# Experts' first products made turned, masked by a choice spread over partitions by DMA, in a one-core attention and experts layer

**Profile.** How to read it: one execution, slowest core, us unless ns; L and a number is a source line. 1 busy time by engine, 2 the same in 40 slices (tenths; PEclk the granted TensorE clock), 3 DMA queues, 4 the chain that set the end, 5 groups by cost and what they waited for, 6 DMA issues and landing times.

```text
span 207.6 us, 3645 instructions
## 1 busy us (share of the span) xinstructions
PE 192.4 (93%) x1246; PEld 98.0 (47%) x1246; DVE 145.6 (70%) x439; ACT 109.2 (53%) x162; POOL 47.7 (23%) x80
## 2 busy tenths in 40 slices
PE   3995996979999999999999999999999999999982
PEld 1554865644455455543444334463454543354551
DVE  1787279899778997999777895786895954603232
ACT  2446343235533533457645884366554768686830
POOL 8113289050221084100121002200012100233220
PEclk9999999699999999999999999999999999999999
DMA  6898574350000065000000000000000000000112
GB/s 207 228 244 200 143 203 128 82 156 0 0 2 3 3 158 147 5 0 0 3 2 0 2 3 0 2 0 3 0 0 3 3 2 2 3 2 0 54 52 101
DMA packets 13908, 11.13 MB, mean 54 GB/s; under 512 B 3802, under 2 KB 13858, under 8 KB 13890
## 3 DMA queue, kind: packets, MB, share of 16 engines
q1 hardware_dynamic: 13890, 10.90, 19.4%
HBM read 3.42 MB, written 1.05 MB: 22 GB/s over the span
## 4 chain that ended last, share of the span: by engine, by line
PE 75%; DVE 15%; issue 4%; ACT 2%; DMA 2%; POOL 2%; POOLq 0%; DVEq 0%; ACTq 0%
PE bank L1092 17%; PE bank L978 16%; PE st L1071 15%; PE bank L847 7%; PE bank L961 6%; DVE masked L774 4%; PE st L847 4%; DVE pm L772 3%; PE bank L1056 3%; DMA x_sb<-in_L_attn_X 2%; PE bank L853 2%; PE bank L1018 2%; POOL xn_sb L478 1%; PE st L906 1%; PE bank L1010 1%
## 5 line engine op out<-in xcount | busy, mean ns | idle before, releaser
L630 ACT ACTIVATE prob<-st 128x1024 f32<-128x1024 f32 (+3 forms) x96 | 74.5, 810 | 45.1 <-PE st L1071 44.5
L774 DVE CUSTOM_DVE_ANT_0 masked<-bank,causal 128x128 bf16<-128x128 f32 (+3 forms) x128 | 59.8, 486 | 16.6 <-PE bank L978 15.5
L978 PE MATMUL bank<-k_stack,q_stack 96*128 96x512 bf16 (+3 forms) x192 | 56.7, 336 | 4.0 <-DVE pm L774 2.7
L772 DVE TENSOR_REDUCE pm<-bank 128x1 f32<-128x512 f32 x64 | 44.0, 688 | 9.4 <-PE bank L978 9.0
L486 POOL TENSOR_SCALAR_AFFINE_SELECT prob<-prob 128x512 f32<-128x512 f32 x32 | 20.3, 634 | 123.6 <-ACT prob L630 123.6
L1071 PE MATMUL st<-q_stack,k_stack 98*128 98x512 bf16 (+3 forms) x192 | 44.0, 327 | 0.0
L1092 PE MATMUL bank<-prob,v_aug 128*32 128x512 f32 (+3 forms) x400 | 41.0, 484 | 0.4 <-POOL prob L486 0.4
L978 PEld LDWEIGHTS bank<-k_stack,q_stack 96*128 96x128 bf16 x192 | 17.3, 97 | 46.1 <-DVE pm L774 21.5
L1071 PEld LDWEIGHTS st<-q_stack,k_stack 98*128 98x128 bf16 x192 | 16.4, 98 | 16.4 <-ACT prob L630 4.8
L961 PE MATMUL bank<-b_T,hmT 128*128 128x256 f32 x64 | 17.4, 386 | 0.0
L847 PE MATMUL bank<-a_T,xnT 128*128 128x512 f32 x48 | 16.6, 451 | 0.1
(11 more groups left out here) (124 smaller groups left out, 183.4 us busy)
## 6 DMA issues: line engine op xcount, KB each, us to landing
k_stack<-parts SPq DMA_DIRECT2D x24, 128.0 KB, 2.5
q_stack<-parts SPq DMA_DIRECT2D x24, 128.0 KB, 2.4
x_sb<-in_L_attn_X SPq DMA_DIRECT2D x2, 512.0 KB, 4.1
out_dram<-x_sb SPq DMA_DIRECT2D x4, 256.0 KB, 2.1
prob<-in_L_ffn_A SPq DMA_DIRECT2D x1, 512.0 KB, 4.6
prob<-in_L_ffn_B SPq DMA_DIRECT2D x2, 256.0 KB, 5.6
prob<-in_L_attn_Wk SPq DMA_DIRECT2D x1, 256.0 KB, 4.8
prob<-in_L_attn_Wq SPq DMA_DIRECT2D x1, 256.0 KB, 5.0
```

The source lines that it names most:

```text
L630: nc.scalar.activation(prob[:, s % NP, 2 * hp:2 * hp + 2, 0:w], st[hp][:, :, 0:w], ACT.Exp)\
L772: nc.vector.reduce_max(pm[:, u % 2, 0, h, b:b + 1], src[:, 0:w], AX.X).then_inc(mx_taken, 1)
L774: nc.vector.tensor_tensor_reduce(out=masked[:, i % 2, 0:w], in0=src[:, 0:w], in1=causal[:, HALF - w:HALF], scale=1.0, scalar=LOW, op0=ALU. ...
L978: nc.tensor.matmul(mx_bank[i % 2][:, 0:w], stack["q"][0:KR, hh, qb * P:(qb + 1) * P], stack["k"][0:KR, hh, k0:k0 + w], start=True, stop=Tr ...
```

**Old kernel.**

- median of 3 runs: 209.26 us (209.06 to 209.5)
- the profiled execution: 209.32 us, span 207.6 us
- TensorE busy: 192.4 us (93%), 1246 matmuls; weight loads 98.0 us
- VectorE busy: 145.6 us (70%)
- ScalarE busy: 109.2 us (53%)
- GpSimd busy: 47.7 us (23%)
- mean granted TensorE clock: 0.992 of full speed

**Computes.**

```python
xn = layernorm(X)
Q, K = (xn @ Wq.T + bq) * scale, (xn @ Wk.T + bk) * scale       # per head
V = xn @ Wv.T + bv
attn = softmax(where(causal, Q @ K.T, -inf))
out_attn = (attn @ V) @ Wo.T + bo

probs = softmax(xn @ Wr.T + br)                                   # 8 experts
expert_idx, expert_weight = argmax(probs), max(probs)
h = einsum('nd,erd->ner', xn, A)                                  # first products, 8 x 64 a token
y = einsum('ner,eor->neo', h, B) / 64                             # second products
out_experts = y[token, expert_idx] * expert_weight
return X + out_attn + out_experts
```

**Modification.** The first products are made turned: "h" now gives, for a half of the tokens and a pair of experts, 128 rows (2 experts x 64) by 512 tokens, with the parts of A stationary and those of the normalised X moving. "y" reads these rows as they stand, and "ht", hm and hmT are gone. The mask therefore has to be by partition: the one-hot choice (now experts by blocks, 64 values a token-in-block) is turned once on TensorE ("oh"), copied by ScalarE, written to a DRAM tensor by DMA, and read back by four DMAs a half, each of which spreads two rows of 512 over 64 partitions each, straight into the tile in which VectorE then multiplies in place. The second half's mask goes into the space of `full` and `rest`, after the last Q and K parts have been cut ("mask" in the plan).

The maxima of a unit are laid out so that one turn of 32 columns replaces four turns of 8, and one row of `mrow` now holds one block. The stacks of Q and K are laid out by halves (half, head, 512) instead of (head, 1024). The PLAN is a new order.

```diff
     PLAN = """
-        w10 wk0 w4 x0 x1 wq0 w4 kq0 kq1 w8 wr0 wv0 x3 at1 x2 bt1 kq2 kq3 v2 lt0 4mx lg0 2mx bo v0 mx router kq4.0 mx
-        choice kq4.1 kq4 mx wo0 mx v1 mx kq5.0 mx kq5.1 2mx kq5 2mx v3 2mx at0 m mx bt0 3mx h0.0 2mx h0.1 2mx h0 2mx st
-        ht0 2mx st mx st mx h1.0 mx h1.1 h1 st pv 2mx st m 2mx 2st h2.0 2mx h2.1 h2 2mx pv ht1 st mx st 2mx y0.0 y0.1
...
+        w10 wk0 w4 x0 x1 wq0 w4 kq0 kq1 w8 bo wv0 at1 x2 x3 v0 wr0 kq2 lt0 3mx lg0 2mx kq3 bt0 2mx kq4.0 kq4.1 kq4 7mx
+        kq5.0 router 2mx wo0 choice bt1 kq5.1 mx kq5 mx v2 at0 m v3 mx oh mx v1 kq6.0 mx kq6.1 2mx kq6 3mx st 2mx st mx
+        st 2mx st mx st h0.0 mx h0.1 h0 pv 2mx h1.0 h1.1 2mx h1 2mx pv m 2mx st mx h2.0 mx h2.1 2mx st mx h2 pv 2mx st
+        mx st mx pv mx kq7.0 2mx kq7.1 2mx kq7 2mx st mask 2mx st mx h3.0 mx h3.1 mx h3 mx 2st mx y0.0 y0.1 pv mx y0.2
...
-        full = sb("full", [P, 2, HALF])
-        rest = sb("rest", [P, 2, HALF])
+        by_rank = sb("by_rank", [P, ERC, HALF])
+        full, rest = by_rank[:, 0:2, :], by_rank[:, 2:4, :]
-        stack = {"k": sb("k_stack", [P, H, S], BF16), "q": sb("q_stack", [P, H, S], BF16)}
+        stack = {"k": sb("k_stack", [P, 2, H, HALF], BF16), "q": sb("q_stack", [P, 2, H, HALF], BF16)}
-        hm = sb("hm", [P, 2, ER])
-        hmT = sb("hmT", [P, 2, ERC, P])
+        hT_of = [sb("hT_first", [P, ERC, HALF]), by_rank]
+        choice_row = sb("choice_row", [E * T, P])
-        mpart = sb("mpart", [P, 2, HB, 2, G], BF16)
-        mrow = sb("mrow", [2 * G, 2, HALF], BF16)
+        mpart = sb("mpart", [P, 2, 2, G, HB], BF16)
+        mrow = sb("mrow", [2 * G * HB, 2, P], BF16)
+        chosen = nc.dram_tensor("chosen", (E, 2, HALF), F32, kind="Internal").ap()
...
+            def choice_to_dram(_):
+                sp.wait_ge(choice_taken, 1)
+                sp.dma_start(chosen.rearrange("e j (t p) -> (e j t) p", p=P), choice_row[:]).then_inc(choice_out, 16)
+
+            def mask(j):
+
+                sp.wait_ge(choice_out, 16)
+                if j:
+                    sp.wait_ge(s_cut[6], 3)
+                    sp.wait_ge(s_cut[7], 3)
+                for q in range(ERC):
+                    sp.dma_start(hT_of[j][:, q, :], chosen[2 * q:2 * q + 2, j, :].unsqueeze(1)
+                                 .broadcast_to([2, R, HALF])).then_inc(s_mask[j][q], 16)
...
-                elif what == "ht":
-                    if i >= 2:
-                        act.wait_ge(filled, at_fill[("y", i - 2)] + 1)
-                    copy_fill(f, hmT[:, i % 2].rearrange("p c n -> p (c n)"))
+            def choice_rows(_):
+                act.wait_ge(choice_turned, 1)
+                nc.scalar.copy(choice_row[:], misc[0:E * T, 0:P]).then_inc(choice_taken, 1)
...
-            def chosen_rows(t):
-                src = take(("h", t)).rearrange("p (e r) -> p e r", e=E)
-                if t >= 2:
-                    dve.wait_ge(filled, at_fill[("ht", t - 2)] + 1)
-                nc.vector.tensor_tensor(hm[:, t % 2, :].rearrange("p (e r) -> p e r", e=E), src,
-                                        onehot[:, t, :].unsqueeze(2).broadcast_to([P, E, R]), ALU.mult)\
-                  .then_inc(read_dve, 1)
+            def chosen_rows(i):
+                j, q = divmod(i, ERC)
+                rows = hT_of[j][:, q, :]
+                dve.wait_ge(s_mask[j][q], 16)
+                nc.vector.tensor_tensor(rows, take(("h", i)), rows, ALU.mult).then_inc(read_dve, 1)
...
-                elif what == "ht":
-                    read(("h", i))
-                    turn(f, [(hm[:, i % 2, q * P:(q + 1) * P], P) for q in range(ERC)])
...
-                return product(bank_of(at_fill[f]), lambda a, k: xnT[a][:, k, t * P:(t + 1) * P],
-                               lambda b, k: a_T[b][:, k, :], slice(n * per, (n + 1) * per))
+                return product(bank_of(at_fill[f]), lambda a, k: a_T[a][:, k, q * P:(q + 1) * P],
+                               lambda b, k: xnT[b][:, k, j * HALF:(j + 1) * HALF], slice(n * per, (n + 1) * per))
...
-                    last = nc.tensor.matmul(bank_of(at_fill[f])[:, 0:D], hmT[:, t % 2, q, :], b_T[:, q, :],
+                    last = nc.tensor.matmul(bank_of(at_fill[f])[:, 0:D], hT_of[t // HB][:, q, t % HB * P:(t % HB + 1) * P], b_T[:, q, :],
                                             start=q == 0, stop=q == ERC - 1)
...
-                for b in range(HB):
-                    last = nc.tensor.transpose(misc[0:2 * G, b * P // 2:(b + 1) * P // 2].bitcast(BF16),
-                                               mpart[:, u % 2, b].rearrange("p k h -> p (k h)"), ident_bf[:])
-                last.then_inc(m_turned, 1)
+                nc.tensor.transpose(misc[0:2 * G * HB, 0:P // 2].bitcast(BF16),
+                                    mpart[:, u % 2].rearrange("p k h b -> p (k h b)"), ident_bf[:]).then_inc(m_turned, 1)
+
+            def choice_turn(_):
+                free_misc(misc_uses.index(("oh", 0)))
+                pe.wait_ge(s_choice, 1)
+                nc.tensor.transpose(misc[0:E * T, 0:P], onehot[:].rearrange("p e t -> p (e t)"), ident[:])\
+                  .then_inc(choice_turned, 1)
```

More of the change, by code:

```diff
@@ L83, in layer_kernel @@
     PLAN = """
-        w10 wk0 w4 x0 x1 wq0 w4 kq0 kq1 w8 wr0 wv0 x3 at1 x2 bt1 kq2 kq3 v2 lt0 4mx lg0 2mx bo v0 mx router kq4.0 mx
-        choice kq4.1 kq4 mx wo0 mx v1 mx kq5.0 mx kq5.1 2mx kq5 2mx v3 2mx at0 m mx bt0 3mx h0.0 2mx h0.1 2mx h0 2mx st
-        ht0 2mx st mx st mx h1.0 mx h1.1 h1 st pv 2mx st m 2mx 2st h2.0 2mx h2.1 h2 2mx pv ht1 st mx st 2mx y0.0 y0.1
-        2mx y0.2 y0 mx pv ht2 2mx st mx h3.0 mx h3.1 2mx h3 st 2mx pv kq6.0 kq6.1 2mx kq6 2mx st mx kq7.0 2mx kq7.1 mx
-        kq7 mx pv 2mx y1.0 y1.1 y1.2 y1 st 2mx h4.0 h4.1 mx h4 2st 2mx m pv 2mx st ht3 2mx pv mx turn 2mx pv st y2.0 mx
@@ L89, in layer_kernel @@
[L89 to L93, removed]
@@ L94, in layer_kernel @@
-        mx pv ht6 2mx pv st mx st mx y6.0 y6.1 2mx y6.2 2st mx pv 2mx y6 mx st mx m st 2mx st pv mx ht7 st 2mx pv 2st
-        2mx out st 2mx pv st pv 2st pv m 2st pv y7.0 st pv st y7.1 y7.2 st y7 pv turn 2st pv st turn 2st pv hT st pv st
-        out st pv turn 2st pv out 2st pv turn2 pv hT2 turn2 out hT2 out
+        w10 wk0 w4 x0 x1 wq0 w4 kq0 kq1 w8 bo wv0 at1 x2 x3 v0 wr0 kq2 lt0 3mx lg0 2mx kq3 bt0 2mx kq4.0 kq4.1 kq4 7mx
+        kq5.0 router 2mx wo0 choice bt1 kq5.1 mx kq5 mx v2 at0 m v3 mx oh mx v1 kq6.0 mx kq6.1 2mx kq6 3mx st 2mx st mx
@@ new lines, in layer_kernel @@
+        st 2mx st mx st h0.0 mx h0.1 h0 pv 2mx h1.0 h1.1 2mx h1 2mx pv m 2mx st mx h2.0 mx h2.1 2mx st mx h2 pv 2mx st
+        mx st mx pv mx kq7.0 2mx kq7.1 2mx kq7 2mx st mask 2mx st mx h3.0 mx h3.1 mx h3 mx 2st mx y0.0 y0.1 pv mx y0.2
+        st mx y0 2mx pv m mx y1.0 st 2mx y1.1 y1.2 2mx st mx y1 2mx st pv mx st mx pv mx turn st 2mx st h4.0 2mx h4.1 mx
+        h4 mx 2st 2mx turn mx pv mx st 2mx st mx pv 2mx pv 2mx 2st hT mx pv 2st m 2mx st 3mx out mx st pv mx st mx st mx
+        pv 2mx out st 2mx st pv mx pv h5.0 2mx st h5.1 h5 mx st mx pv 2mx st mx turn mx pv mx y2.0 2mx y2.1 mx st mx st
@@ new lines, in layer_kernel @@
+        2mx st mx st mx pv 2mx st pv y2.2 st 2mx pv mx y2 st 2mx m st mx h6.0 2mx h6.1 h6 2st mx pv st 2mx y3.0 y3.1
+        y3.2 st 2mx st pv 2mx y3 st mx st mx h7.0 pv 2mx h7.1 h7 st 2mx pv 2mx st mx turn mx pv mx 2st 2mx hT pv 2mx st
+        y4.0 y4.1 2mx st y4.2 pv mx y4 2mx st pv m 2mx 2st y5.0 y5.1 y5.2 y5 2st 2mx pv 2st 2mx out mx 2pv mx 2st 2mx
+        y6.0 st mx y6.1 y6.2 mx 2st y6 2mx 2pv st mx st 2mx pv m 2st 2mx pv mx st mx st turn pv 2mx 2st out mx 2st mx pv
+        y7.0 mx 2st mx 2pv y7.1 y7.2 y7 st m 2st pv turn st pv 2st hT 2st 2pv st out st pv st turn st pv out 2st pv
@@ L97, in layer_kernel @@
+        turn2 pv hT2 turn2 out hT2 out
     """
@@ L100, in layer_kernel @@
     NB = 4
-    REPEATED = ("mx", "st", "pv", "m", "turn", "hT", "out", "turn2", "hT2")
+    REPEATED = ("mx", "st", "pv", "m", "oh", "turn", "hT", "out", "turn2", "hT2")
     pe_jobs = []
@@ L125, in layer_kernel @@
     fills = [k[0] for w, k in pe_jobs if w == "fill"]
-    opening = [f for f in fills if f[0] not in ("h", "ht", "y") and not (f[0] == "kq" and f[1] >= EARLY)]
+    opening = [f for f in fills if f[0] not in ("h", "y") and not (f[0] == "kq" and f[1] >= EARLY)]
     SPLIT = ("wk", "wq", "wv", "x", "at")
     reader = {"wk": "dve", "wq": "dve", "x": "dve", "kq": "kq", "wr": "act", "lt": "act", "lg": "dve", "wv": "dve",
-              "at": "dve", "v": "dve", "bt": "act", "wo": "act", "h": "dve", "ht": "act", "y": "dve"}
+              "at": "dve", "v": "dve", "bt": "act", "wo": "act", "h": "dve", "y": "dve"}
     def read_by(i):
@@ L153, in layer_kernel @@
     LAST = NU - 1
-    misc_uses = [(w, k[0]) for w, k in pe_jobs if w in ("m", "turn", "hT") or (w, k) == ("turn2", (0,)) or (w == "out" and k[0] < 2 * NQ - 2)
```

(61 more changed lines are left out.)

**Estimate beforehand.** The prediction took TensorE to set the pace from about 50 to 190 us, with VectorE close behind. Taking 7.1 us off 209.3 us and giving 2 us back made 204.2 us, range 201.8 to 208.5.

**Effect.** New time over old: 1.1221, so slower.

The kernel after takes 234.69 us (233.25 to 236.35, median of 4 runs) against 209.16 us before (208.94 to 209.5) on the same chip: ratio 1.1221, 95% interval 1.1181 to 1.1262. It is 25.5 us slower. Its profiled execution has a span of 233.8 us. (Of the kernel with four pieces further down, the profiled run was disturbed: it took 301.14 us at a TensorE clock of 0.56; it is left out of that kernel's time, and its trace is used for the transfer rate alone.)

What follows compares the result with a forecast made beforehand.

Steps and rivals of the forecast that it cites:

- TensorE bounds the middle of the kernel, and work taken from it shortens the end: From about 50 to 190 us TensorE, busy 95 to 100%, sets the pace; only part of work removed goes to VectorE.
- The sum, 7.1 us off TensorE and 2 us given back: Whole kernel: 209.3 - 7.1 + 2 = 204.2 us, with at most 7.1 us of turns taken off TensorE.
- The 24 turns fewer of the maximum's rows: On TensorE, 24 of the 32 turns of the maximum's rows go: three quarters of 3.1 us, 2.3 us.
- The turn of the choice: One turn added on TensorE, 0.16 us by the mean share of the masked rows' turns (5.0/32).
- the 2 us: VectorE's masking may take back 1 to 2 us; the opening's new order may move 1 us either way.
- the 2% of the chain at line 853: Turns at line 853 have 2% of the span, rounded, 4 us, said to include other turns of the opening.
- The price of the mask's way through memory: Choice out to memory and back, 1 MB a half: some 8 us at 4.1 us for 512 KB.
- The way to a slower end: VectorE holds the maxima behind a late mask, near 213 us: At the first masked block VectorE waits, holding the maxima; a stall of about 10 us eats the gain; slower 0.13.

Runs made afterwards that it cites:

- the kernel with four pieces: Kernel with the mask by expert (one row per transfer, eight a half), its source written as 4 x 16 equal pieces, 4 outermost in place of 64: 214.04 us, ratio 1.0251.

**Why the prediction was wrong.**

The main cause: the transfers that spread the mask over partitions had an outermost size of 2 and ran at the pace of 2 of 16 DMA engines (DMA share 0.13, 49 GB/s), so that a mask of 1 MB takes about 21 us at that rate. The small transfers with the maximum's rows stood behind it in the same in-order queue, and TensorE waited 19.1 us for them. So the kernel took 234.69 us, against 209.16 us before. When the mask was issued as one row over 64 partitions at a time (the wide mask below), bytes, queue and order stayed, and the time fell to 204.51 us.

- **TensorE bounds the middle of the kernel, and work taken from it shortens the end.** Right where no narrow mask holds it up. With the wide mask the kernel took 204.51 us, 4.6 us under the 209.14 us of before, with TensorE busy 188.1 us in place of 192.4 us; 204.2 us had been forecast. The reading under it was loose at its edges: in the kernel before VectorE, put at 7 to 9 of 10 us up to 190 us, is busy 1.39 us in 180:190, and ScalarE, put at 5 to 7, is busy 3.94 us in 70:80.
- **The sum, 7.1 us off TensorE and 2 us given back.** It put the mask's transfers at nothing, and the next point has their price. Its result fits the run with the wide mask, in part by luck, as two of its terms were off. The 24 turns fewer of the maximum's rows were priced at 2.3 us, by a share of busy time; with this part of the change alone put into the kernel before, with its layout of rows and stacks, the time fell by 0.9 us and their busy time from 3.1 to 1.8 us, since one turn alone is not a quarter of four turns back to back. The turn of the choice, put at 0.16 us, is 0.3 us. That makes 5.0 + 1.3 - 0.3 = 6.0 us of turns less. TensorE's busy time as a whole fell by 4.3 us, as other groups grew, the second products for one from 17.4 to 18.0 us; why they grew, and whether VectorE and the opening gave back any of the 2 us, was not tried apart. The remark that the 2% of the chain at line 853 held other turns of the opening too does not hold: the turns into `bank` at that line are the 32 of the masked rows alone. Nothing in the sum rests on it.
- **The price of the mask's way through memory. This step failed.** The forecast put the mask at nothing, and the way to a slower end took for it the rate of another transfer (the input, 512 KB in 4.1 us, some 128 GB/s), and so some 8 us for 1 MB in place of about 21. The input's transfer has 128 partitions outermost on both sides. The mask's source was 2 rows by 64 repetitions, and it moved at 49 GB/s. With the same bytes in eight transfers a half and 2, 4 or 64 equal pieces outermost, it moved at 45, 97 and 178 GB/s (DMA shares 0.13, 0.26 and 0.61), and the kernel took 238.12, 214.04 and 204.51 us. The Trainium skill (DMA: Bandwidth & Descriptors, Why a DMA increments its semaphore by 16 and not by 1) states that a transfer uses the largest number of engines up to 16 that divides the outermost sizes of both sides. The shares for 2 and 4 pieces agree (2/16 and 4/16); by that rule 64 pieces have all 16, of which a share of 0.61 shows at least ten (0.61 x 16 = 9.8).
- **The way to a slower end: VectorE holds the maxima behind a late mask, near 213 us.** Half right. It was the mask, but VectorE's wait for it was 3.9 us. The prediction never asked who stands behind the mask in SyncE's queue: parts of K, and the rows of the maximum that the next unit's scores need, which had not been waited for at all in the kernel before. With these rows alone moved to ScalarE's queue, and the mask left narrow, the kernel took 216.18 us: of the 30.2 us between the narrow and the wide mask 18.5 us went with the shared queue, and 11.7 us remained with the mask itself.
- **The size of the loss.** Against the run with the wide mask, the span of the profiled execution is 31.0 us longer (233.8 and 202.8 us). TensorE is idle for 22.4 us of it (span less busy: 37.1 and 14.7 us), and 18.7 us of these are the scores' wait for the rows (19.1 less 0.4 us). The other 8.6 us are busy time, 196.7 in place of 188.1 us: behind the long waits the same matmuls ran at a lower granted clock, 0.83 in 60:70, 0.66 in 70:80, 0.93 in 90:100, 0.50 in 100:110 and 0.72 in 110:120, against 1.00 in each of these windows with the wide mask. Busy time times what the clock lacked, summed over these five windows, is an estimate of 7.5 us (1.1 + 2.3 + 0.3 + 1.1 + 2.7). A further 1.3 us by the same working lies in 20:30, at 0.84, before any mask was issued; the two together, 8.8 us, are about the busy time that differs, and the second part need not be the mask's.

**What to carry to other kernels.**

Price a transfer by its own shape, not by a transfer of like size: look at the outermost size on both sides, and hold the DMA share of the windows against sixteenths (0.13 was 2 of 16 here, 0.26 was 4). Write a broadcast with a large size outermost: here 64 equal rows outermost ran at 178 GB/s, where the same bytes with 2 outermost ran at 45. Before a long transfer is put in a queue, list what follows it there; a small one that the critical engine needs should not stand behind it. When a profile shows a long wait for a small transfer, look at what was issued ahead of it: the 14 us for 8 KB here were a wait for a mask.

**What the runs showed of the hardware.**

- SyncE itself was held while the narrow mask was under way: an issue of usually 0.6 us took up to 7.38 us. With the wide mask the eight issues of the first mask took 0.5 to 0.6 us each.
- Another queue did not get the maximum's rows clear of the narrow mask: issued on ScalarE's queue, they still took 6.18 us from issue to landing beside the second mask, where such rows took 2.08 us in the run with the wide mask, issued before any mask. Their own destination is 2 rows outermost, so this is one narrow transfer beside another; a wide one was not tried.
- An idle stretch cost TensorE twice. In 14 us of almost nothing (93.4 to 107.8 us) the granted clock fell to 0.50 of full speed, the lower level of 1.2 GHz. TensorE then worked without a gap from 108 to 118 us, at 0.50 in 108:114 and at 1.00 in 116:118. With the wide mask the clock is 1.00 in every window of 10 us.
